# A gated slot attention and BitLinear layer on eight cores: the attention's chunk loop reordered so that pieces of neighbouring chunks interleave

### Which function is being tuned?

```python
def _gsa(q, k, v, s, f, scale):          # time-major
    gk = jnp.exp(f)
    def step1(S, inp):
        qt, kt, st, gt = inp
        S = S * gt[..., None, :] + kt[..., :, None] * st[..., None, :]
        return (S, jnp.einsum('bhk,bhkm->bhm', qt * scale, S))
    _, ok = jax.lax.scan(step1, S0k, (q, k, s, gk))
    qv = jax.nn.softmax(ok, axis=-1)
    def step2(S, inp):
        qt, st, vt, gt = inp
        S = S * gt[..., :, None] + st[..., :, None] * vt[..., None, :]
        return (S, jnp.einsum('bhm,bhmv->bhv', qt, S))
    _, ov = jax.lax.scan(step2, S0v, (qv, s, v, gk))
    return ov

def _L0_attn_ref(hidden_states, Wq, Wk, Wv, Wf, g_w, Wo):   # H=4, DK=DV=M=256
    q = silu(hidden_states @ Wq.T); k = silu(... @ Wk.T); v = silu(... @ Wv.T)
    f = jax.nn.log_sigmoid(hidden_states @ Wf.T) / 8.0
    s = 1.0 - jnp.exp(f)
    o = jax.nn.silu(_gsa(q, k, v, s, f, 1.0))
    rms = o * jax.lax.rsqrt(jnp.mean(o * o, axis=-1, keepdims=True) + 1e-5)
    return (rms * g_w) @ Wo.T

xn = _layernorm(x, axis=-1)              # x: (4, 4096, 1024) f32
x = x + _L0_attn_ref(xn, ...) + _L0_ffn_ref(xn, ...)   # ffn: quantized gate/up/down, 1024 -> 4096 -> 1024
```

### What was edited?

`emit_A` is cut into `emit_LN` (load, layernorm, transposing DMA), `emit_A2a` (projections, activations), `emit_A2b` and `emit_A2c` (gates), and `emit_chain` into the functions `chainA` to `chainE`, called for each head. The loop calls them in a new order. `emit_LN` runs one chunk ahead of the projections; the first head of the chunk before is spread over `emit_A2a`, `emit_A2b` and `emit_B1`; the second comes after it. The exponential and the logarithm of f are issued before the three Silu, not after them. No arithmetic instruction is added or taken away; table loads are placed by the compiler.

```diff
-            def emit_A(c):
+            def emit_LN(c):
...
+                @block.gpsimd
+                def _(g, c=c, pp=pp, gi=gi):
+                    S.wait(g, "dv", mk_xn_hist.get(gi - 2, 0))
+                    S.wait(g, f"qx{pp}", S.val(f"qx{pp}"))
+                    g.dma_start(out=xin[:, pp * D:(pp + 1) * D],
+                                in_=ap_x[c * C:(c + 1) * C, :]
+                                ).then_inc(S.h[f"qx{pp}"], 16)
...
+                    S.wait(v, f"qt{pp}", mk_xnT_hist.get(gi - 2, 0))
...
+            def emit_A2a(c):
...
                 def _(sc, mk_proj=mk_proj, sl2=sl2):
                     S.wait(sc, "pe", mk_proj)
+                    i = sc.activation(out=etmp[:], in_=ps_f[:], func=AF.Exp, scale=-1.0)
+                    S.guard(sc, i, "sc")
+                    i = sc.activation(out=spf[:], in_=etmp[:], func=AF.Ln, bias=1.0)
+                    S.guard(sc, i, "sc")
                     sc.activation(out=QTb[:, sl2:sl2 + 512], in_=ps_q[:], func=AF.Silu)
                     sc.activation(out=Kb[:], in_=ps_k[:], func=AF.Silu)
                     i = sc.activation(out=Vb[:, sl2:sl2 + 512], in_=ps_v[:], func=AF.Silu)
-                    S.guard(sc, i, "sc")
-                    i = sc.activation(out=etmp[:], in_=ps_f[:], func=AF.Exp, scale=-1.0)
-                    S.guard(sc, i, "sc")
-                    i = sc.activation(out=spf[:], in_=etmp[:], func=AF.Ln, bias=1.0)
                     S.inc(i, "sc")
...
+            def emit_A2b(c):
...
                 @block.tensor
-                def _(t, c=c, mk_silu=mk_silu,
-                      mk_chv=M.get(c - 2, {}).get("chainv", 0)):
+                def _(t, mk_silu=mk_silu,
+                      mk_chg=M.get(c - 1, {}).get("atm0", 0)):
                     S.wait(t, "sc", mk_silu)
-                    S.wait(t, "dv", mk_chv)
+                    S.wait(t, "dv", mk_chg)
...
+            def emit_A2c(c):
...
-            def emit_chain(c):
+            def chainA(c, h, mk_extra=0):
...
+                def _(t, hs=hs, mk_w=max(M[c]["st"], mk_extra)):
+                    S.wait(t, "dv", mk_w)
+                    for dkh in range(2):
+                        i = t.matmul(out=ps_m1[:, 0:128],
+                                     lhsT=KTb[:, hs + dkh * 128:hs + (dkh + 1) * 128],
+                                     rhs=QTb[:, hs + dkh * 128:hs + (dkh + 1) * 128],
+                                     start=(dkh == 0), stop=(dkh == 1))
+                    for mh in range(2):
+                        i = t.matmul(out=ps_m1[:, 128 + mh * 128:128 + (mh + 1) * 128],
+                                     lhsT=stb[:, hs + mh * 128:hs + (mh + 1) * 128],
+                                     rhs=identb[:], start=True, stop=True)
...
+            def chainB(c, h):
...
+            def chainC(c, h, mk_stcur):
+                @block.tensor
+                def _(t, mk_w=max(M[c][f"qt{h}"], mk_stcur)):
+                    S.wait(t, "dv", mk_w)
...
+            def chainD(c, h, mk_stcur):
...
+            def chainE(c, h):
...
+            emit_LN(0)
             for c in range(nch):
-                emit_A(c)
+                if c + 1 < nch:
+                    emit_LN(c + 1)
+                if c >= 1:
+                    chainA(c - 1, 0)
+                emit_A2a(c)
+                if c >= 1:
+                    chainB(c - 1, 0)
+                emit_A2b(c)
+                emit_A2c(c)
...
+                if c >= 1:
+                    stc = M[c]["st"]
+                    chainC(c - 1, 0, stc)
+                    chainD(c - 1, 0, stc)
                 emit_B1(c)
-                if c > 0:
-                    emit_chain(c - 1)
+                if c >= 1:
+                    chainE(c - 1, 0)
+                    chainA(c - 1, 1, M[c - 1]["qtTv0"])
+                    chainB(c - 1, 1)
+                    chainC(c - 1, 1, stc)
+                    chainD(c - 1, 1, stc)
+                    chainE(c - 1, 1)
```

More of the change, by code:

```diff
@@ L319, in build_nc @@
         mk_xn_hist = {}
+        mk_xnT_hist = {}
         mk_proj_hist = {}
@@ L366, in emit_A @@
                 xnbs = xnbf[:, pp * D:(pp + 1) * D]
-                xnTs = lambda dc: xnT[:, pp * 1024 + dc * 128:pp * 1024 + (dc + 1) * 128]
-                sl2 = pp * 512
-                mk_x = S.val(f"qx{pp}")
[L371 to L379, removed]
+                @block.gpsimd
[5 more added lines that the diff above has]
+                                ).then_inc(S.h[f"qx{pp}"], 16)
+                S.c[f"qx{pp}"] += 16
+                mk_x = S.val(f"qx{pp}")
                 @block.vector
@@ L401, in emit_A, with _ @@
                 mk_rv = S.val("sc")
+                M.setdefault(c, {})["rv"] = mk_rv
                 @block.vector
-                def _(v, mk_rv=mk_rv, xslice=xslice, xnbs=xnbs):
+                def _(v, mk_rv=mk_rv, xslice=xslice, xnbs=xnbs, gi=gi, pp=pp):
                     S.wait(v, "sc", mk_rv)
+                    S.wait(v, f"qt{pp}", mk_xnT_hist.get(gi - 2, 0))
                     i = v.tensor_scalar_mul(out=lncol[:, 4:5], in0=lncol[:, 0:1],
@@ L423, in emit_A, with _ @@
                 S.c[f"qt{pp}"] += 16
-                mk_xnT = S.val(f"qt{pp}")
+                mk_xnT_hist[gi] = S.val(f"qt{pp}")
+            def emit_A2a(c):
+                pp = c % 2
+                gi = hpg * nch + c
+                sl2 = pp * 512
+                xnTs = lambda dc: xnT[:, pp * 1024 + dc * 128:pp * 1024 + (dc + 1) * 128]
                 @block.tensor
-                def _(t, pp=pp, c=c, mk_xnT=mk_xnT,
+                def _(t, pp=pp, c=c, gi=gi,
                       mk_prev=M.get(c - 1, {}).get("state", mk_state0h)):
-                    S.wait(t, f"qt{pp}", mk_xnT)
+                    S.wait(t, f"qt{pp}", mk_xnT_hist[gi])
                     S.wait(t, "dv", mk_prev)
@@ L456, in _ @@
                     i = sc.activation(out=Vb[:, sl2:sl2 + 512], in_=ps_v[:], func=AF.Silu)
-                    S.guard(sc, i, "sc")
-                    i = sc.activation(out=etmp[:], in_=ps_f[:], func=AF.Exp, scale=-1.0)
-                    S.guard(sc, i, "sc")
-                    i = sc.activation(out=spf[:], in_=etmp[:], func=AF.Ln, bias=1.0)
                     S.inc(i, "sc")
-                mk_silu = S.val("sc")
+                M[c]["silu"] = S.val("sc")
+            def emit_A2b(c):
+                sl2 = (c % 2) * 512
+                mk_silu = M[c]["silu"]
                 @block.tensor
-                def _(t, c=c, mk_silu=mk_silu,
-                      mk_chv=M.get(c - 2, {}).get("chainv", 0)):
+                def _(t, mk_silu=mk_silu,
+                      mk_chg=M.get(c - 1, {}).get("atm0", 0)):
                     S.wait(t, "sc", mk_silu)
-                    S.wait(t, "dv", mk_chv)
+                    S.wait(t, "dv", mk_chg)
                     for j in range(4):
@@ L491, in _ @@
                     S.inc(i, "sc")
-                mk_dd = S.val("sc")
+                M[c]["dd"] = S.val("sc")
+            def emit_A2c(c):
+                sl2 = (c % 2) * 512
+                mk_dd = M[c]["dd"]
                 @block.tensor
@@ L507, in _ @@
                 @block.vector
-                def _(v, mk_dc=mk_dc, mk_dd=mk_dd, mk_kt=mk_kt, sl2=sl2):
+                def _(v, mk_dc=mk_dc, mk_dd=mk_dd, sl2=sl2):
                     S.wait(v, "sc", mk_dd)
@@ L518, in _ @@
                     S.inc(i, "dv")
-                M[c] = {"st": S.val("dv"), "silu": mk_silu, "dd": mk_dd,
-                        "rv": mk_rv}
+                M[c]["st"] = S.val("dv")
             def emit_B1(c):
@@ L582, in emit_B1 @@
                 M[c]["state"] = S.val("dv")
-            def emit_chain(c):
+            def chainA(c, h, mk_extra=0):
                 sl2 = (c % 2) * 512
-                rsl = ((c - 1) % 3) * 1024
[L587 to L598, removed]
-                        for mh in range(2):
[L600 to L661, removed]
-                        S.guard(v, i, "dv")
-                        i = v.scalar_tensor_tensor(out=qtb[:], in0=eok[:],
-                                                   scalar=smcol[:, 2:3],
-                                                   in1=Df[:, hs:hs + 256],
-                                                   op0=ALU.mult, op1=ALU.mult)
-                        S.inc(i, "dv")
-                    mk_qt = S.val("dv")
-                    @block.tensor
-                    def _(t, mk_qt=mk_qt):
-                        S.wait(t, "dv", mk_qt)
-                        for mh in range(2):
-                            i = t.matmul(out=ps_m1[:, 128 + mh * 128:128 + (mh + 1) * 128],
-                                         lhsT=qtb[:, mh * 128:(mh + 1) * 128], rhs=identb[:],
-                                         start=True, stop=True)
-                        S.inc(i, "pe")
-                    mk_qtTp = S.val("pe")
-                    @block.vector
-                    def _(v, mk_qtTp=mk_qtTp):
```

(207 more changed lines are left out.)

### What did one profiled run look like?

The page is one execution under the profiler, slowest core; times in us unless marked ns, Lnnn a source line. Parts: engine busy times, 40 slices in busy tenths (PEclk is TensorE's granted clock), DMA queues, the critical chain, the costliest instruction groups (busy, mean ns, idle before and its releaser), DMA issues.

```text
span 8057.4 us, 37909 instructions; the slowest of 8 cores (7996.2 to 8057.4 us)
## 1 busy us (share of the span) xinstructions
PE 2813.9 (35%) x11130; PEld 1257.3 (16%) x11130; DVE 2163.6 (27%) x4976; ACT 1436.2 (18%) x2000; POOL 335.7 (4%) x583
## 2 busy tenths in 40 slices
PE   0000033333333332333333333325534543552554
PEld 0000011111111121121112111211111111111211
DVE  2222122222222223222222222232222213223221
ACT  0000012222222222222222222212002101200200
POOL 0001100000000000000000000000100010010010
PEclk9999975555555555555555555558657656756765
DMA  4442220000000002000000000011222122131222
GB/s 159 155 149 91 87 42 12 12 12 12 12 12 12 15 10 52 12 12 12 12 12 12 12 12 12 11 60 62 67 59 66 54 75 62 50 86 52 63 63 60
DMA packets 201144, 371.56 MB, mean 46 GB/s; under 512 B 127216, under 2 KB 135408, under 8 KB 193776
## 3 DMA queue, kind: packets, MB, share of 16 engines
q0 software_dynamic: 80880, 331.39, 12.9%
q1 hardware_dynamic: 120064, 37.76, 2.2%
HBM read 314.58 MB, written 41.94 MB: 44 GB/s over the span
## 4 chain that ended last, share of the span: by engine, by line
PE 30%; DMA 24%; DVE 23%; ACT 14%; issue 8%; DVEq 1%; ACTq 0%; POOLq 0%; SPq 0%; POOL 0%
DMA wdslab<-wdq_s 4%; PE pd L1011 4%; DMA xnT<-xnbf 4%; PE pd L1201 3%; DMA wtmp<-wdT 3%; PE ps_q L438 3%; PE pd L1017 3%; DMA wslab<-wgq_s 2%; DMA wslab<-wuq_s 2%; ACT L653 2%; DMA wtmp<-wgT 2%; PE ps_k L444 2%; DMA wtmp<-wuT 2%; PE ps_g L502 2%; PE ps_m L498 1%
## 5 line engine op out<-in xcount | busy, mean ns | idle before, releaser
L1011 PE MATMUL pd<-xqTg,wslab 128*128 128x512 bf16 x1024 | 369.2, 526 | 771.1 <-DVE guT L1047 290.2
L438 PE MATMUL ps_q<-xnT,wq_b 128*128 128x128 bf16 x2048 | 222.3, 305 | 1059.3 <-DMA xnT<-xnbf 1059.3
L511 DVE CAST KTb<-ps_m 128x512 bf16<-128x512 f32 x64 | 44.3, 692 | 2027.5 <-PE ps_g L502 2027.5
L1201 PE MATMUL pd<-wdslab,gcvt 128*128 128x512 bf16 x1024 | 449.7, 593 | 358.6 <-DMA wdslab<-wdq_s 236.2
L438 PEld LDWEIGHTS ps_q<-xnT,wq_b 128*128 128x128 bf16 x2048 | 209.2, 144 | 1074.7 <-issue 1074.7
L653 ACT ACT_TABLE_LOAD x128 | 164.2, 1283 | 1174.6 <-DVE smcol L635 1174.6
L1029 ACT ACT_TABLE_LOAD x128 | 164.2, 1283 | 912.6 <-PE pd L1017 912.6
L1047 DVE TENSOR_TENSOR guT<-pd,sgT 128x512 f32<-128x512 f32 x128 | 88.6, 692 | 862.2 <-ACT sgT L1029 862.2
L399 ACT ACT_TABLE_LOAD x64 | 82.1, 1283 | 1160.4 <-DVE lncol L392 1160.4
L1017 PE MATMUL pd<-xqTg,wslab 128*128 128x512 bf16 x1024 | 285.9, 429 | 0.0
L1011 PEld LDWEIGHTS pd<-xqTg,wslab 128*128 128x128 bf16 x1024 | 116.2, 122 | 996.8 <-issue 962.1
(11 more groups left out here) (191 smaller groups left out, 5489.9 us busy)
## 6 DMA issues: line engine op xcount, KB each, us to landing
wdslab<-wdq_s POOLq DMA_DIRECT2D x256, 256.0 KB, 2.9
wtmp<-wgT POOLq DMA_DIRECT2D x16, 2048.0 KB, 8.4
wtmp<-wuT POOLq DMA_DIRECT2D x16, 2048.0 KB, 8.0
wtmp<-wdT POOLq DMA_DIRECT2D x64, 512.0 KB, 3.5
xin<-x POOLq DMA_DIRECT2D x64, 512.0 KB, 4.9
wslab<-wgq_s POOLq DMA_DIRECT2D x32, 1024.0 KB, 6.1
wslab<-wuq_s POOLq DMA_DIRECT2D x32, 1024.0 KB, 6.2
wgq_s<-wqb POOLq DMA_DIRECT2D x8, 1024.0 KB, 4.6
```

The lines of the kernel that those rows point to most:

```text
L438: i = t.matmul(out=ps_q[:, j * 128:(j + 1) * 128], lhsT=wq_b[:, dc * 512 + j * 128:dc * 512 + (j + 1) * 128], rhs=xnTs(dc), start=(dc == 0 ...
L1011: i = t.matmul(out=pd[0][:, 0:512], lhsT=wslab[:, gbase + dc * 512 + isl * 128: gbase + dc * 512 + (isl + 1) * 128], rhs=xqTg[:, dc * GTOK ...
L1201: i = t.matmul(out=pd[sg * 2 + bi2][:, half * 512:(half + 1) * 512], lhsT=gcvt[:, ppd * 256 + bi2 * 128: ppd * 256 + (bi2 + 1) * 128], rhs ...
```

### What were the times without the change?

| what | value |
|---|---|
| time, median of 3 runs | 8040.61 us (8028.83 to 8043.83) |
| profiled execution: its own time | 8059.08 us |
| profiled execution: span of the slowest core | 8057.4 us |
| spans of the eight cores | 7996.2 to 8057.4 us |
| busy: TensorE, VectorE, ScalarE, GpSimd | 35%, 27%, 18%, 4% |
| chain that ended last: PE, DMA, DVE, ACT, issue | 30%, 24%, 23%, 14%, 8% |
| mean granted TensorE clock, cores | 0.665 to 0.669 of full speed |
| ACT_TABLE_LOAD, mean of one | 1283 ns |

### Did it help?

The kernel now needs 13.8% less time.

The changed kernel takes 6927.34 us (median of 8 runs, 6917.96 to 6939.47) against 8040.73 us of the kernel before, measured beside it. The ratio is 0.8616 with a 95% interval of 0.8606 to 0.8625: 1113 us less, or 13.8%. The direction was forecast, and the time lies within the range; the forecast of 7015 us was 88 us too high.

A forecast was written before the change was run, and what follows sets the result against it. No engine bounds the kernel; nearly all of a chunk is one serial chain across engines. Three savings sum to 16.32 us a chunk, over 62 chunks 1012 of 8040.61 us: 7029 us, lowered to 7015 us, between 6900 and 7130.

The forecast's parts named there:

- The layernorm and its transposing DMA one chunk ahead: Before each chunk's projections: issuing the next chunk's layernorm and transposing DMA one chunk ahead saves 7.94 us a chunk.
- TensorE's wait before the projections: Before each chunk's projections: TensorE's idle time of 8.78 us goes.
- the first head's four small matmuls: Before the projections: they take the idle time's place, two pairs at 0.42 us a pair.
- The first head's chain between the projections and the state update: After the state update today, 8.52 us; laid between projections and state update, it saves 7.10 us a chunk.
- The transposition of qt and the product behind it: In the first head's chain: only these stay on the path, 1.42 us, as long as the second head's.
- The head's exponential with its table load: In the first head's chain: the exponential runs while TensorE does the f32 matmuls of the gates.
- The table load ahead of the gates' exponentials: On ScalarE: these exponentials now follow the head's exponential, not a logarithm, so their 1.28 us load should go.
- TensorE's clock may rise a little: On TensorE: shorter gaps may raise the mostly low granted clock, so 7015 us rather than 7029 us.
- Slower, if the pieces block each other in the engines' order: In each chunk: blocked pieces bring the 16.32 us back with 1 us on top, about 8100 us; slower 0.02.

### Why was the prediction right, and where its sum was off?

The main cause of the gain is that two stretches left a bare serial chain which handed over between the engines. A chunk of 128 tokens fell from 65.7 to 47.8 us, and 62 chunks of 17.9 us are about 1110 of the 1113 us measured. The largest part, 10.3 us, is TensorE's wait for the layernorm and its transposing DMA before each chunk's projections. The forecast had 16.32 us a chunk, in three terms.

1. *The layernorm and its transposing DMA one chunk ahead: 7.94 us forecast, 10.3 us measured.* The mechanism was right. With this part alone the kernel took 7345.7 us against about 8026 us beside it. The 10.3 us are what a chunk grows by when, in the changed kernel, the layernorm is taken back to its own chunk (58.1 against 47.8 us); nearly all of it lies between the state update's first matmul and the next projections, 28.4 in place of 18.2 us. This term was mis-sized twice. First, TensorE's wait before the projections was read as 8.78 us from one chunk, and that chunk was one of the last two of a pass over the 32 chunks. Those have no further load of x beside their transposition. In nearly all others the load of the next x is issued within half a microsecond of the transposition, which then lands after 4.6 us in place of 3.0, and the wait is about 10.4 us. With the load held back until the transposition had landed, it was 8.8 us in nearly all chunks of the kernel before. That is 1.6 us of the 2.4 us missing. Second, the first head's four small matmuls were put down at 0.84 us between the second head and the projections; they run without a gap, and the projections start 0.22 us after the second head's last matmul ends.
2. *The first head's chain between the projections and the state update: 7.10 us forecast, 7.6 us measured.* Also right. With this part alone the kernel took 7568.3 us (458 us less) and 58.1 us a chunk in place of 65.7; added to the layernorm's part, it is worth 6.8 us (54.6 to 47.8). The transposition of qt and the product behind it kept 1.21 us of the path, not 1.42. The head's exponential with its table load ran beside the f32 matmuls of the gates, as forecast.
3. *The table load ahead of the gates' exponentials: 1.28 us forecast, 0 measured.* This step failed. It said that a load goes where the function before it is an exponential too. The load stayed, 64 times at 1283 ns, because each block of ScalarE's program (one function under `@block.scalar`) begins with one. The trace of the kernel before had shown it: in its feed-forward stage a Silu alone in its block has a load 128 times of 128, although in 124 of them the activation ahead of it was the same Silu. With the two exponential blocks emitted as one, with the same work in it, the load went, and the kernel took 6810.8 us, a ratio to before of 0.8484 in place of 0.8616. The Trainium skill, "ScalarE activation tables: per-element evaluation and per-set limits", section "Table sets in the compiler and the runtime", says that the back end places the table loads per block. The traces agree: each of these blocks has a load at its start. That the three Silu now come after the exponential and the logarithm changed nothing (6924.7 us with the old order).

The terms measured are 10.3, 7.6 and 0, together 17.9 us, with the layernorm's part counted next to the other and the interleaving's alone; counted the other way round they are 11.1 and 6.8. The two that were too small outweighed the one that should not have been there. That the forecast came so close is in part luck: the misread wait and the small matmuls left out about 2.4 us a chunk, 146 us in all, and the table load that did not go put 1.28 us a chunk, 79 us, on the other side.

*TensorE's clock may rise a little: 15 us below the sum.* The direction was right, the size small. The granted clock in the attention stage (1100 to 2500 us) went from 0.58 to 0.61 of full speed, and the projections' matmuls up to the f product start 0.4 us earlier in the chunk (the first f matmul 6.7 us, not 7.1, after the first q matmul). That is some 20 us over 62 chunks, and it is contained in the terms above.

*Slower, if the pieces block each other in the engines' order, about 8100 us.* It did not happen: 60 of 64 chunks have no wait before the projections, and the two parts' gains nearly add (0.0849 and 0.0571 of the time before, 0.1384 together).

### What carries over to other kernels?

Where every engine is idle most of the time, follow one period of the loop from engine to engine and count what leaves that chain; here the busy times hardly changed (ScalarE's 1436.2 and 1436.4 us) while the kernel got 13.8% faster. Take a wait from the median over the whole loop, not from one period, and never from the last periods, where the prefetch of the next input is missing. Here ScalarE's functions were cut into blocks by the way they were emitted, and each block paid a table load: emit neighbouring activations of one table as one block. Before counting on a load to vanish, look in the trace for the same case: two blocks in a row with the same function, and whether the second still has its load.

### What did the runs show of the hardware?

- A transposing DMA of 128x1024 bf16 within on-chip memory lands after 3.0 us with no load of x beside it, and after 4.6 us (median) in the kernel whose 512 KB load is issued within half a microsecond of it. In the changed kernel it still takes 4.6 us (median), but no longer on the path.
- In one experiment a shorter wait was partly given back by the clock. With the wait before the projections at 8.8 us, not 10.4, the k matmuls took 631 ns in median in place of 379, and 0.8 of 1.7 us a chunk were lost again. What sets the moment at which the clock rises was not tried and stays open. The other way round, with one table load less ten of 62 chunks ran about 2.2 us faster than the median chunk of the same kernel (44.3 against 46.5 us), with the f32 matmuls behind it at the higher clock.
- Each block of ScalarE's program began with a table load of 1.28 us, also where the block before it had used the same function (in the feed-forward stage 128 loads for 128 blocks, 124 of them behind the same Silu). Merging two such blocks took the load away.
- A table load cost its 1.28 us and no more: the median chunk fell by 1.29 us when it went, on a ScalarE that had been idle before it. Between the logarithm and the first Silu, where the tables do change, 1.37 us pass from the end of the one to the start of the other, and 1.28 of them are the load:

```profile
3002.66 0.63 ACT L454 ACTIVATE spf<-etmp 128x512 f32<-128x512 f32 x1
3003.37 1.28 ACT L456 ACT_TABLE_LOAD   x1
3004.66 0.60 ACT L456 ACTIVATE QTb<-ps_q 128x512 bf16<-128x512 f32 x1
```

The Trainium skill, "ScalarE: Activation LUTs", section "What ACT_TABLE_LOAD costs", gives about 1283 ns, which these rows show too, and about 1.38 us of draining on top for a switch to a different set, which the 1.37 us between logarithm and Silu leave no room for; the measurement decides.
